# Deferring a slot's last graph steps into the next slot's logits, with a shorter prologue and a two-part output store

**Profiler page.** The page is one execution under the profiler, slowest core; times in us unless marked ns, Lnnn a source line. Parts: engine busy times, 40 slices in busy tenths (PEclk is TensorE's granted clock), DMA queues, the critical chain, the costliest instruction groups (busy, mean ns, idle before and its releaser), DMA issues.

```text
span 4541.9 us, 73946 instructions
## 1 busy us (share of the span) xinstructions
PE 3919.0 (86%) x22455; PEld 3157.5 (70%) x22455; DVE 3517.7 (77%) x12690; ACT 2319.1 (51%) x6477; POOL 3165.1 (70%) x3340
## 2 busy tenths in 40 slices
PE   3477678788888888888899999999999999999998
PEld 3266566666676667677677777777777777777776
DVE  7788878887887888788787777877777777787772
ACT  3366666666666677676533334334343343434333
POOL 0376677777766676676777777777777777777773
PEclk8788888998988899999999999999999999999999
DMA  2355455555555555455443333333333333333332
GB/s 73 89 159 152 146 156 161 168 160 159 166 152 165 152 171 172 150 184 158 147 121 105 120 106 105 120 106 119 106 105 119 105 120 106 106 120 106 106 106 70
DMA packets 281694, 592.29 MB, mean 130 GB/s; under 512 B 60480, under 2 KB 165056, under 8 KB 280000
## 3 DMA queue, kind: packets, MB, share of 16 engines
q0 software_dynamic: 159744, 436.42, 32.5%
q1 hardware_dynamic: 121536, 150.96, 10.6%
HBM read 572.85 MB, written 14.29 MB: 129 GB/s over the span
## 4 chain that ended last, share of the span: by engine, by line
PE 54%; POOL 13%; ACT 12%; DVE 12%; issue 8%; DMA 1%; DVEq 0%; POOLq 0%; ACTq 0%
PE ps L709 24%; POOL big L561 13%; PE ps L746 10%; PE ps L731 8%; ACT big L911 7%; PE ps L637 4%; PE ps L736 3%; DVE big L1135 2%; PE ps L639 2%; DMA big<-adj_cols 1%; PE ps L723 1%; ACT big L973 1%; ACT big L949 1%; PE ps L696 1%; ACT big L898 1%
## 5 line engine op out<-in xcount | busy, mean ns | idle before, releaser
L561 POOL DMA_INDIRECT big<-kv_table,row_no x3328 | 3159.8, 949 | 1283.6 <-issue 1019.3
L709 PE MATMUL ps<-big 128*128 128x256 f32 x6656 | 1606.9, 403 | 275.0 <-ACT big L911 189.6
L709 PEld LDWEIGHTS ps<-big 128*128 128x128 f32 x6656 | 1345.4, 204 | 527.9 <-ACT big L911 219.5
L1377 DVE TENSOR_SCALAR_CACHE_REDUCE big<-ps 128x512 f32<-128x512 f32 x576 | 398.3, 692 | 559.6 <-PE ps L731 553.6
L731 PE MATMUL ps<-big 128*128 128x512 f32 (+3 forms) x1568 | 729.9, 576 | 116.8 <-DVE big L1377 109.7
L962 ACT ACTIVATE big<-big,nmax 128x512 f32<-128x512 f32 (+3 forms) x784 | 520.5, 665 | 605.2 <-DVE nmax L1393 604.9
L746 PE MATMUL ps<-big 128*128 128x128 f32 x5616 | 754.0, 278 | 39.7 <-ACT big L973 36.1
L746 PEld LDWEIGHTS ps<-big 128*128 128x128 f32 x5616 | 683.8, 192 | 70.8 <-ACT big L973 65.0
L973 ACT COPY big<-ps 128x512 f32<-128x512 f32 (+3 forms) x784 | 413.9, 543 | 485.2 <-PE ps L736 483.9
L1135 DVE SCALAR_TENSOR_TENSOR big<-ps,neg_d,big 128x256 bf16<-128x256 f32 x1352 | 543.2, 475 | 81.6 <-ACT big L898 78.9
L731 PEld LDWEIGHTS ps<-big 128*128 128x128 f32 x1568 | 242.9, 193 | 381.1 <-DVE big L1377 372.0
(11 more groups left out here) (150 smaller groups left out, 4178.1 us busy)
## 6 DMA issues: line engine op xcount, KB each, us to landing
big<-adj_cols SPq DMA_DIRECT2D x338, 256.0 KB
big<-kv_table,row_no POOLq DMA_INDIRECT x3328
kv_spill<-big SPq DMA_DIRECT2D x48, 256.0 KB, 4.6
big<-kv_spill SPq DMA_DIRECT2D x8, 1536.0 KB, 7.1
big<-kv_spill SPq DMA_DIRECT2D x8, 1280.0 KB, 6.9
big<-kv_spill SPq DMA_DIRECT2D x8, 1024.0 KB, 5.7
big<-kv_spill SPq DMA_DIRECT2D x8, 768.0 KB, 4.9
big<-kv_spill SPq DMA_DIRECT2D x8, 512.0 KB, 4.3
```

What stands on the lines that cost most here:

```text
L561: nc.gpsimd.indirect_dma_start(rows_of(n)[:, k, :], None, kv_table[:, :], bass.IndirectOffsetOnAxis(ap=row_no[:, n.ring, k:k + 1], axis=0) ...
L709: mm = pe.matmul(ps[:, B_KV, 0:256], diag[:, n.d, k, :], rows[:, k, :], start=(k == 0), stop=(k == TOPK - 1))
L1377: nc.vector.tensor_scalar(prob[:, c * 512:c * 512 + w], ps[:, bank, 0:w], SCALE, None, ALU.mult, ALU.max, accum_out=smax[:, c:c + 1]).then ...
```

**Timings so far.**

| what | value |
|---|---|
| time, median of 3 | 4544.44 us |
| profiled execution, and its span | 4543.68 us, 4541.9 us |
| TensorE, VectorE, ScalarE, GpSimd busy | 86%, 77%, 51%, 70% of the span |
| x normalised, first transpose (line 590) starts | 28.80 us |
| last part of h copied out (line 1084) | 40.42 us |
| exponentials of the factors (line 877) start, after the column sums | 51.77 us |
| splitting on VectorE | 52.53 to 89.6 us |
| first gather starts | 165.09 us |
| one gather of 128 rows on GpSimd, and from its end to the next | 0.95 us, 0.30 us |
| 400 to 2000 us: TensorE waits for diagonals (line 911) | 135.8 us, 50 times |
| 400 to 2000 us: TensorE line 731 waits for VectorE line 1377 | 86.6 us, 66 times |
| 400 to 2000 us: GpSimd waits for the rows to be summed (line 709) | 101.9 us, 44 times |
| 1000 to 1500 us, busy | TensorE 410.91, VectorE 398.93, ScalarE 328.32, GpSimd 355.15 of 500 us; clock 0.90 |
| 2300 to 4450 us, busy | TensorE 2082.06, GpSimd 1625.53 of 2150 us; clock 1.00 |

**Task.**

```python
# graph layer; x is the layernormed input (3327, 128)
h = (x @ W).reshape(n, heads, head_dim)
src = jnp.einsum('nhd,d->nh', h, a[:head_dim, 0])
dst = jnp.einsum('nhd,d->nh', h, a[head_dim:, 0])
e = src[:, :, None] + dst.T[None, :, :]
e = jnp.where(e > 0, e, ALPHA * e)
e = jnp.where(adj[:, None, :] > 0, e, NEG_INF)
attn = jax.nn.softmax(e, axis=-1)
out = jnp.einsum('nhm,mhd->nhd', attn, h)          # then a layernorm with gamma, beta
# memory layer; x is x + graph output, layernormed
q = (x @ Wq).reshape(b, n, HEADS, DIM) * DIM ** (-0.5)
kv_scores, indices = _pk(x, Wq_pk, pk_keys)        # top 16 of 128*128 per head, softmax
k = jnp.einsum('bnhk,bnhkd->bnhd', kv_scores, keys_table[ind])
v = jnp.einsum('bnhk,bnhkd->bnhd', kv_scores, values_table[ind])
sim = jnp.where(causal, jnp.einsum('bihd,bjhd->bhij', q, k), neg)
out = jnp.einsum('bhij,bjhd->bhid', jax.nn.softmax(sim, axis=-1), v)
return out.transpose(0, 2, 1, 3).reshape(b, n, HEADS * DIM) @ Wo   # added to x
```

**Patch.** The last graph steps of a slot, as many as the next slot has logits pieces after the first, are left for the next slot, where TensorE does one after each piece but the last. In the prologue x is loaded and normalised in two parts (12 and 14 tiles) and the transposes and products with the weights follow each part; ScalarE empties the first seven banks alone; the exponentials of the factors come ahead of the column sums' copy; two buffers hold the scaled h, ScalarE casts the first two bf16 parts and VectorE writes the third by its subtraction. The masks of the first pass are kept in a buffer of their own (13 pairs) and serve the second pass too, whose adjacency is not loaded again. The output is stored in two parts, tiles 0 to 23 once all but the last two slots are added, and the last two tiles at the end. The diagonals are made as before.

```diff
@@ -150,11 +150,26 @@
+    def kept_steps(v):
+        if v < 0 or v + 1 >= UA:
+            return range(0)
+        r = steps_of(v)
+        return r[len(r) - min(len(r), chunks[unit(v + 1).t] - 1):]
+    def own_steps(v):
+        r = steps_of(v)
+        return r[:len(r) - len(kept_steps(v))]
     def steps_done(v):
+    def mask_no(q):
+        return q if q < PAIRS else q - PAIRS
     def masks_done(v):
-        return (steps_done(v) + 1) // 2
+        return mask_no((steps_done(v) + 1) // 2)
@@ -294,7 +309,15 @@
         assert o_w + 2 * P + 2 * GH <= o_graph
-        scaled = big[:, 0:T // 2 * GH * HX].rearrange("p (t h n) -> p t h n", t=T // 2, h=GH)
+        SC = T // 2 * GH * HX
+        scaled = [big[:, o_pk + k * SC:o_pk + (k + 1) * SC].rearrange("p (t h n) -> p t h n", t=T // 2, h=GH) for k in range(2)]
+        assert 2 * SC <= 2 * NH * (P + NK) and PAIRS * 2 * W2 <= o_h
+        first_masks = big[:, 0:PAIRS * 2 * W2].bitcast(BF16).rearrange("p (b k m n) -> p b k m n", b=PAIRS, k=2, m=2)
+        def mask_pair(n, k):
+            return first_masks[:, n, k, :, :] if n < PAIRS else masks[:, n % RM, k, :, :]
         hit_flat = hit[:, :, :].rearrange("p k n -> p (k n)")
...
@@ -430,8 +459,11 @@
         HF = (T + HT - 1) // HT
-        F_XT, F_H = 0, CH
+        T1 = 12
+        order = ([("x", c) for c in range(T1 // 4)] + [("h", c) for c in range(T1 // HT)]
+                 + [("x", c) for c in range(T1 // 4, CH)] + [("h", c) for c in range(T1 // HT, HF)])
         F_WC = CH + HF
+        assert order[F_WC - 9] == ("x", T1 // 4)
         F_HS = F_WC + 2 * NH // 4
@@ -439,18 +471,17 @@
         def by_dve(f):
-            return f % 2 == 1 and not F_WC <= f < F_END
+            return f % 2 == 1 and not F_WC <= f < F_END and f >= F_WC - 9
         def prologue_fill(f):
-            if f < F_H:
-                c = f
-                return xT[:, c * 512:c * 512 + chunk(c)], chunk(c)
             if f < F_WC:
-                c = f - F_H
+                kind, c = order[f]
+                if kind == "x":
+                    return xT[:, c * 512:c * 512 + chunk(c)], chunk(c)
                 n = min(HT, T - HT * c)
@@ -468,7 +499,8 @@
         def _(sp):
-            sp.dma_start(xres[:], x).then_inc(x_in, 16)
+            for k, (t0, t1) in enumerate(((0, T1), (T1, T))):
+                sp.dma_start(xres[:, t0:t1, :], x[:, t0:t1, :]).then_inc(x_in[k], 16)
             for dst, src in ((w_ext[:, 0:P], gnn_w), (a_sb, a_both)):
@@ -478,6 +510,7 @@
                 p, i = divmod(q, PAIRS)
+                p += p > 0
                 if q >= RA:
@@ -530,9 +563,13 @@
                 load_early(h, TA // 2, UA + (h - 1) * NL)
+            out_tiles = out.rearrange("(t p) c -> p t c", p=P)
+            sp.wait_ge(y_added, NU - 2)
+            sp.dma_start(out_tiles[:, 0:T - 2, :], xres[:, 0:T - 2, :]).then_inc(out_done, 16)
             sp.wait_ge(y_added, NU)
-            sp.dma_start(out.rearrange("(t p) c -> p t c", p=P), xres[:]).then_inc(out_done, 16)
+            sp.dma_start(out_tiles[:, T - 2:T, :], xres[:, T - 2:T, :]).then_inc(out_last, 16)
             sp.wait_ge(out_done, 16)
+            sp.wait_ge(out_last, 16)
@@ -581,22 +618,23 @@
-            pe.wait_ge(xn_ready, 1)
             pe.wait_ge(wa_ready, 1)
-            for c in range(CH):
-                f = F_XT + c
+            for f in range(F_WC):
+                kind, c = order[f]
+                if order[f] == ("x", 0):
+                    pe.wait_ge(xn_ready, 1)
+                if order[f] == ("x", T1 // 4):
+                    pe.wait_ge(xn_ready, 2)
+                if kind == "h" and order[f - 1][0] == "x":
+                    need_emptied(pe, f)
                 room(f)
-                for j in range(chunk(c) // P):
-                    mm = pe.transpose(ps[:, f % 8, j * P:(j + 1) * P], xn[:, 4 * c + j, :], ident[:])
-                mm.then_inc(filled, 1)
-            need_emptied(pe, F_H)
-            for c in range(HF):
-                f = F_H + c
-                room(f)
-                for j in range(min(HT, T - HT * c)):
-                    t = HT * c + j
-                    mm = pe.matmul(ps[:, f % 8, j * HE:(j + 1) * HE], xT[:, t * P:(t + 1) * P], w_ext[:], start=True, stop=True)
+                if kind == "x":
+                    for j in range(chunk(c) // P):
+                        mm = pe.transpose(ps[:, f % 8, j * P:(j + 1) * P], xn[:, 4 * c + j, :], ident[:])
+                else:
+                    for j in range(min(HT, T - HT * c)):
+                        t = HT * c + j
+                        mm = pe.matmul(ps[:, f % 8, j * HE:(j + 1) * HE], xT[:, t * P:(t + 1) * P], w_ext[:], start=True, stop=True)
                 mm.then_inc(filled, 1)
...
@@ -749,7 +787,8 @@
                 n, before, nxt, ahead = unit(v), unit(v - 1), unit(v + 1), unit(v + AHEAD)
-                steps = steps_of(v) if graph else ()
+                kept, steps = (kept_steps(v - 1), own_steps(v)) if graph else ((), ())
                 turned = block_at(v - 3) if graph else None
@@ -766,6 +805,8 @@
                         scores(ahead)
+                    if c < len(kept):
+                        graph_step(kept[c])
                 if turned is not None:
@@ -866,18 +907,25 @@
             act.wait_ge(var_ready, 1)
-            nc.scalar.activation(stat[:, 2, :], stat[:, 1, :], ACT.Sqrt, bias=eps[:], scale=1.0 / P).then_inc(std_ready, 1)
-            for f in range(F_END):
-                if not by_dve(f):
-                    dst, w = prologue_fill(f)
-                    act.wait_ge(filled, f + 1)
-                    nc.scalar.copy(dst, ps[:, f % 8, 0:w]).then_inc(emptied[0], 1)
+            nc.scalar.activation(stat[:, 2, 0:T1], stat[:, 1, 0:T1], ACT.Sqrt, bias=eps[:], scale=1.0 / P).then_inc(std_ready, 1)
+            def empty(first, last):
+                for f in range(first, last):
+                    if not by_dve(f):
+                        dst, w = prologue_fill(f)
+                        act.wait_ge(filled, f + 1)
+                        nc.scalar.copy(dst, ps[:, f % 8, 0:w]).then_inc(emptied[0], 1)
+            empty(0, F_WC - 9)
+            act.wait_ge(var_ready, 2)
+            nc.scalar.activation(stat[:, 2, T1:T], stat[:, 1, T1:T], ACT.Sqrt, bias=eps[:], scale=1.0 / P).then_inc(std_ready, 1)
+            empty(F_WC - 9, F_HS)
             act.wait_ge(offs_ready, 1)
             nc.scalar.activation(u_fac[:], u_fac[:], ACT.Exp).then_inc(fac_ready, 1)
+            empty(F_HS, F_END)
@@ -892,10 +940,10 @@
                     act.wait_ge(relu_done, q + 1)
-                    if q >= RM:
-                        act.wait_ge(step_done, 2 * (q - RM) + 2)
-                    nc.scalar.activation(masks[:, q % RM, 0, :, :], adj_pair[:, q % RA, :, :], ACT.Sign)
-                    nc.scalar.activation(masks[:, q % RM, 1, :, :], adj_pair[:, q % RA, :, :], ACT.Sign,
+                    if q >= PAIRS + RM:
+                        act.wait_ge(step_done, 2 * (q + PAIRS - RM) + 2)
+                    nc.scalar.activation(mask_pair(q, 0), adj_pair[:, q % RA, :, :], ACT.Sign)
+                    nc.scalar.activation(mask_pair(q, 1), adj_pair[:, q % RA, :, :], ACT.Sign,
                                          scale=-1.0).then_inc(mask_ready, 1)
...
@@ -981,6 +1029,8 @@
                     mask_pairs(*late_masks)
+                for b, k in roots:
+                    block_root(b, k)
@@ -992,22 +1042,26 @@
-                        mid = max(a, min(b, RM + steps_done(v - 1) // 2))
-                        slot(unit(v), unit(v + 1), unit(v + AHEAD), unit(v + 2), (a, mid), (mid, b), block_at(v - 3))
-                        for k in range(2):
-                            if block_at(v - k) is not None:
-                                block_root(block_at(v - k), k)
+                        mid = max(a, min(b, RM + steps_done(v - 1) // 2 - PAIRS))
+                        slot(unit(v), unit(v + 1), unit(v + AHEAD), unit(v + 2), (a, mid), (mid, b), block_at(v - 3),
+                             [(block_at(v - k), k) for k in range(2) if block_at(v - k) is not None])
                     else:
             with act.If(general < 1):
-                mask_pairs(0, 2 * PAIRS)
+                for i, (g, part) in enumerate(parts):
+                    half, k = divmod(g, 2)
+                    act.wait_ge(scaled_ready, i + 1)
+                    nc.scalar.copy(split_sb[:, half * (T // 2):(half + 1) * (T // 2), :, k, part, :], scaled[g % 2]).then_inc(part_ready, 1)
+                    if i % 2:
+                        mask_pairs(2 * (i // 2), 2 * (i // 2) + 2)
+                mask_pairs(8, PAIRS)
                 block_root(0, 0)
                 x3_keep(0)
-                mask_pairs(2 * PAIRS, masks_done(0))
+                mask_pairs(PAIRS, masks_done(0))
                 early_part(True)
...
@@ -1075,8 +1129,31 @@
             nc.vector.memset(eps[:], LN_EPS).then_inc(eps_set, 1)
-            dve.wait_ge(x_in, 16)
```

(83 more changed lines are left out.)

**Predicted.** The prediction took three touched stages, prologue, early slots and end, each with its own limit, and left the late slots unchanged. It summed 4544 - 14 - 15 - 5 = 4510 us, range 4488 to 4528.

**After the run.** Faster: a run takes 1.4% less time than it did.

The changed kernel takes 4478.25 us (median of four runs, 4471.05 to 4486.24) against 4542.72 us: a ratio of 0.9859, 95% interval 0.984 to 0.9879, 64 us less.

The account below looks back on a forecast made before the run.

Parts of the forecast that it names:

- GpSimd leaves only 0.3 us in an ordinary slot, so a third of the moved time counts, 15 us: Early slots: 16 gathers take 20.0 us, an ordinary slot 20.3 us; only longer slots gain in full; 15 us saved.
- A deferred step takes 0.52 us off the chain: Early slots: 86 steps, each two halves of 0.26 us, move into TensorE's waits; at most 45 us leave the chain.
- slots which combine a block hang on VectorE: Early slots: of the longer slots, which alone gain in full, those combining a block depend on VectorE; no separate size.
- Prologue, 14 us: Start of kernel: gates at about 78 us, second pass ending at 120 to 130 instead of 138; 14 us saved.
- the second pass needs no loads and masks: Prologue: without them, the second pass's 52 steps run at VectorE's 0.79 us to 1.0 us, ending at 120 to 130.
- Store, 5 us: End of kernel: with two tiles left to store, about 3 us after issue instead of 7.8 us; 5 us saved.
- The feared other side: Early slots: kept steps delay logits 0.5 to 1 us in 59 slots, GpSimd starves, some 50 us lost: 4560 us; slower 0.03.

**Why the time fell by 64 us and not by 34.**

**Main cause.** The deferral of the last graph steps is worth 36 us, where 15 us had been forecast: with no step deferred and all else as changed, the kernel took 4514.2 us against 4478.3 us. The prologue and the store give the other 30 us, where 19 us had been forecast. The deferral works by taking TensorE's work off the chain from one sum of rows to the next, not by filling an idle engine: with the deferred steps cut to almost nothing the kernel took 4476.0 us, the same as with them, while six idle matmuls in the place of nearly each, with all steps back in their slots, gave 4510.0 us. In slots 40 to 63 the stretch from the end of the rows (the 32 matmuls that sum a slot's gathered rows) to the output's copy falls from 6.64 us with nothing deferred to 5.89 us.

**"GpSimd leaves only 0.3 us in an ordinary slot, so a third of the moved time counts, 15 us": wrong, and the step that cost most.** The 20.0 us for 16 gathers is a limit over several slots and not on each one. Slots 16 to 31, in which nothing is deferred, do run about at it, 320.7 us for 16 or 20.04 us each, before and after (20.6 us each in three other traces). In slots 40 to 63 a slot took 21.76 us in the mean before, because the slots that combine a block take 23 to 26 us; while those last GpSimd goes on gathering, and the ordinary slots behind them may run below 20.0 us. They did: two that had taken 20.5 and 20.2 us stood at 18.3 and 18.2 us after. GpSimd's own pace is some 20.3 us, as it also pauses 2.25 us or more, in place of 0.30, before the second gather of every seventh slot. So the room was about 1.4 us a slot, not 0.3, and the mean slot took 1.0 us of it (21.70 without deferral, 20.69 with). GpSimd's waits for the rows to be summed in slots 40 to 63, with nothing deferred and then in the changed kernel, show that little is left there:

```profile
POOL big L598 <- PE ps L747: 36.4, 18, 6.1
```

```profile
POOL big L598 <- PE ps L747: 4.5, 8, 2.3
```

**"A deferred step takes 0.52 us off the chain": a term was left out, and the price does not hold everywhere.** The last step of a pass carries the four matmuls of the next pass's source terms, 0.89 us, and goes with them. Once in four slots that makes 0.52 + 0.89 / 4 = 0.74 us a slot, as measured (0.75). Deferring the source terms alone, with every step in its own slot, gave 4501.5 us, 12.8 us less than with nothing deferred. In slots 64 to 79, where two steps are deferred, the way to the copy became 0.59 us shorter and not twice 0.52 us (7.61 to 7.02 us); why is open. The count was slightly off too: 88 steps are deferred, one in each of 32 slots and two in each of 28, not 86.

**What the sum had no term for: the clock.** The granted clock in slots 40 to 63 is 0.90 with nothing deferred and 0.93 with the deferral. In single slots it is 0.92 before and 1.00 after, where TensorE no longer falls to the lower of its two levels, 1.2 of 2.4 GHz, for a part of the slot. The rows of a slot go from 8.87 to 8.08 us, as much as the moved work itself. The Trainium skill, "TensorE: Matmul & The Clock Gate", Part 1, says that the throttled state is the default and that activity releases it. By that rule alone the idle matmuls should have done it too, and they brought the rows to 8.63 us only, while slots with the steps cut, and so with less activity, reached 8.38 us. What goes with the clock here is that the slot is shorter; but the rows are a part of the slot, so that this does not tell cause from effect. Which gap in the slot decides is left open.

**The gain per step is not a constant.** Of 0.75 us of work and 0.79 us of clock, 0.52 us came back in slots 40 to 63 as a longer wait between ScalarE's diagonals and the rows (0.96 to 1.48 us). Of these 12.5 us in 24 slots, 9.4 us lie in three (44, 52 and 60), in which VectorE has a block to combine before it reads the first piece of logits, so that TensorE cannot start the second. TensorE's wait there in one of them, with nothing deferred and then in the changed kernel:

```profile
1301.14 1.65 PE L769 MATMUL ps<-big 128*128 128x384 f32 x2 [4.10 <-DVE big L1475]
```

```profile
1281.94 1.65 PE L769 MATMUL ps<-big 128*128 128x384 f32 x2 [6.40 <-DVE big L1475]
```

So the forecast was right that slots which combine a block hang on VectorE. In slots 64 to 79, where the rows already took 7.7 us and two steps are deferred, 0.59 us of work and 0.57 us of clock stand against 0.80 us of wait. Deferring only into the 32 slots with two pieces of logits gave 4482.5 us: the other 56 steps are worth 4 us or nothing. At 0.52 us each they should have been worth 29 us.

**"Prologue, 14 us": the right way, too small, and one reason wrong.** The first rows were summed 24 us earlier in the profiled run and 22 us earlier in five kernels with the same prologue. The first gate was forecast at 78 us and came at 73.0 us (74.9 to 75.4 us in the others, 90.05 us before). The passes were forecast to end at 120 to 130 us, and their sums were read at 116.8 us (141.06 us before). There the reason given, that the second pass needs no loads and masks, was wrong: with all masks made again the passes took 44.4 instead of 43.8 us. It was the buffer of 13 pairs, in which ScalarE works ahead during the splitting: with a ring of five it had stood still for 29.22 us and then waited for loads pair by pair, and VectorE had waited 6.2 us for masks in the two passes, against 0.5 us with all masks made again and nothing in the changed kernel. No run had the old ring with the rest of the new prologue.

**"Store, 5 us": right.** The end comes 2.3 us after the last issue instead of 7.8 us, 5.5 us less.

**The feared other side did not come.** The deferred steps stood in waits, and GpSimd did not starve: between 400 and 2000 us its wait for the rows to be summed fell from 101.9 to 62.6 us, as the waits after show:

```profile
POOL big L598 <- issue: 386.7, 1184, 4.1
...
PE ps L747 <- ACT big L959: 109.5, 41, 5.6
...
POOL big L598 <- PE ps L747: 62.6, 26, 11.1
```

**Left open.** Slots 80 to 87 took 178.7 us before and 182.3 us after, also 182.1 us with nothing deferred, but 178.2 us with the steps cut. Slots 96 to 207, which the change does not touch, took 2222.9 us before and 2217.9 to 2220.7 us in all seven kernels after. No edit here explains these few microseconds.

**What to carry to other kernels.**

A limit by an engine that works ahead through buffers is one on the mean over several periods: take the slack from the mean period (here 21.7 against some 20.3 us), not from the shortest period in view. When work is moved, list what is chained to it, here 0.89 us of source terms behind every fourth slot's last step, and ask which chain it leaves; whether its new place was idle matters less. Before a saving is put down to work left out, ask whether the room made for it was what let the engine run ahead.

**What the runs showed of the hardware that was not expected.**

The 32 matmuls that sum a slot's rows took 7.19 us at a granted clock of 1.00 and up to 10.2 us, 8.86 us most often, in slots where it was lower for a part. The clock did not follow the activity put into one wait: 127 more matmuls in 24 slots moved it from 0.90 to 0.91, a shorter chain with 95 fewer matmuls to 0.92. One and the same stretch can be had at two clocks: slots 16 to 31, with the same instructions, took 320.7 us at a granted clock of 0.89 in five traces and some 330 us at 0.86 in three.

GpSimd issues its gathers 0.30 us apart, but before the second gather of every seventh early slot it paused 2.25 to 4.07 us, waiting for nothing that the profile shows. One such gather in the trace of the changed kernel:

```profile
1178.25 0.94 POOL L598 DMA_INDIRECT big<-kv_table,row_no  x1 [2.37 <-issue]
```
